# Three buffers in place of two for the unit products of a DLRM tower

### What does this kernel compute?

```python
e = jnp.stack([tbl_0[ids[:, 0]], ..., tbl_39[ids[:, 39]]], axis=1)   # 512, 40, 64
viW = jnp.einsum('bpd,pde->bpe', e[:, i_idx, :], W)                  # 780 pairs i < j
z = jnp.einsum('bpe,bpe->bp', viW, e[:, j_idx, :])
h = jnp.concatenate([z, dense_ctx], axis=1)
h = jnp.maximum(h @ W_top1 + b_top1, 0.0)                            # 796 -> 512
h = jnp.maximum(h @ W_top2 + b_top2, 0.0)                            # 512 -> 256
y = h @ W_top3                                                       # 256 -> 1
```

### What does the change do?

The ring of buffers for v products holds three where it held two. The plan, the instructions and their order stay. The number enters at the allocation, in the place that a product takes, and in the wait ahead of a product.

```diff
-V_RING = 2
+V_RING = 3
```

### What does the profiler show before the change?

The page is one execution under the profiler, slowest core; times in us unless marked ns, Lnnn a source line. Parts: engine busy times, 40 slices in busy tenths (PEclk is TensorE's granted clock), DMA queues, the critical chain, the costliest instruction groups (busy, mean ns, idle before and its releaser), DMA issues.

```text
span 361.8 us, 5339 instructions
## 1 busy us (share of the span) xinstructions
PE 318.8 (88%) x1408; PEld 111.7 (31%) x1408; DVE 297.7 (82%) x294; ACT 228.6 (63%) x1485; POOL 220.2 (61%) x181
## 2 busy tenths in 40 slices
PE   2999999999998788897999889899999896767997
PEld 1654322333322232232333323233333231212332
DVE  3986787779999999997779999997789999999530
ACT  1011000027977888996599999797589989993232
POOL 6777777777774379787448988883477630002700
PEclk9999999999999899999999999999999999996999
DMA  7691113483222122221212321220113000000000
GB/s 218 177 310 35 27 27 83 116 288 85 56 57 49 60 56 65 55 60 51 66 30 75 80 62 49 66 52 2 58 67 110 1 0 1 2 1 1 0 2 0
DMA packets 16299, 23.50 MB, mean 65 GB/s; under 512 B 4767, under 2 KB 5279, under 8 KB 16270
## 3 DMA queue, kind: packets, MB, share of 16 engines
q1 hardware_dynamic: 11918, 18.70, 16.7%
q0 software_dynamic: 4352, 4.47, 6.4%
HBM read 23.15 MB, written 0.00 MB: 64 GB/s over the span
## 4 chain that ended last, share of the span: by engine, by line
PE 82%; issue 9%; ACT 5%; DVE 2%; DMA 1%; SPq 0%; DVEq 0%; ACTq 0%
PE u_ps L705 29%; PE u_ps L709 22%; PE z_ps L727 12%; PE t_ps L650 5%; PE t_ps L644 4%; ACT s_prod L503 3%; PE t_ps L670 3%; PE z_ps L644 2%; PE u_ps L765 2%; PE u_ps L650 2%; DMA h_part<-in_tbl 1%; DVE unit_sums L598 1%; ACT c_prod L493 1%; PE u_ps L771 1%; PE t_ps L681 0%
## 5 line engine op out<-in xcount | busy, mean ns | idle before, releaser
L503 ACT ACTIVATE s_prod<-s_prod 128x64 f32<-128x64 f32 x704 | 168.8, 246 | 3.8 <-DVE s_prod L586 3.8
L451 POOL DMA_INDIRECT gathered<-in_tbl,ids_sb x128 | 122.4, 956 | 39.4 <-issue 37.2
L463 POOL TENSOR_TENSOR c_prod<-c_prod,emb 128x1024 f32<-128x1024 f32 x38 | 89.4, 2365 | 79.3 <-ACT c_prod L493 79.0
L705 PE MATMUL u_ps<-w_sb,emb 64*128 64x512 f32 x448 | 118.2, 628 | 22.0 <-issue 21.9
L503 ACT ACTIVATION_READ_ACCUMULATOR s_prod<-s_prod 128x1 f32 x704 | 135.4, 192 | 0.0
L709 PE MATMUL u_ps<-emb,w_sb 64*128 64x512 f32 x352 | 94.0, 628 | 7.6 <-issue 7.3
L591 DVE TENSOR_TENSOR v_prod<-u_ps,gathered 128x1024 f32<-128x1024 f32 x68 | 83.3, 1225 | 15.7 <-PE u_ps L705 7.3
L598 DVE TENSOR_REDUCE unit_sums<-v_prod 128x16 f32<-128x1024 f32 x68 | 82.1, 1209 | 0.0
L577 DVE TENSOR_TENSOR t_prod<-u_ps,emb 128x1024 f32<-128x1024 f32 x50 | 59.2, 1218 | 13.4 <-PE u_ps L709 13.4
L705 PEld LDWEIGHTS u_ps<-w_sb,emb 64*128 64x128 f32 x448 | 39.1, 187 | 92.6 <-issue 92.2
L586 DVE TENSOR_TENSOR s_prod<-u_ps,gathered 128x1024 f32<-128x1024 f32 x44 | 53.5, 1218 | 6.5 <-PE u_ps L705 5.6
(11 more groups left out here) (37 smaller groups left out, 81.3 us busy)
## 6 DMA issues: line engine op xcount, KB each, us to landing
w_sb<-in_w_entries SPq DMA_DIRECT2D x50, 256.0 KB, 2.7
gathered<-in_tbl,ids_sb POOLq DMA_INDIRECT x128, 2.5
w_sb<-in_w SPq DMA_DIRECT2D x1, 1792.0 KB
z_sb<-in_ids_t SPq DMA_DIRECT2D x6, 256.0 KB, 3.9
h_part<-in_tbl SPq DMA_DIRECT2D x6, 224.0 KB
gathered<-in_w SPq DMA_DIRECT2D x1, 512.0 KB, 4.2
h_part<-in_tbl SPq DMA_DIRECT2D x6, 26.0 KB
lone<-in_tbl,ids_sb POOLq DMA_INDIRECT x8, 2.4
```

Source lines behind the costliest of these rows:

```text
L451: nc.gpsimd.indirect_dma_start(out=gathered_tile(m, bt)[:, side * D:(side + 1) * D], out_offset=None, in_=tables[q], in_offset=bass.Indire ...
L463: nc.gpsimd.tensor_tensor(c_prod[:, k % C_RING, :, :], c_prod[:, k % C_RING, :, :], by, ALU.mult).then_inc(c_ready, 1)
L503: last = nc.scalar.activation(one, one, ACT.Copy, accum_out=unit_sums[:, bt, first + f:first + f + 1])
L705: nc.tensor.matmul(out, emb[rows, a, x * P:(x + 1) * P], w_sb[rows, ring, :], start=True, stop=True).then_inc(u_ready, 1)
```

### How fast was the old version?

| | before |
|---|---|
| median of 3 runs | 363.9 us (363.63 to 367.21) |
| profiled execution, time | 363.75 us |
| profiled execution, span | 361.8 us |
| TensorE busy (PE) | 318.8 us, 88% |
| VectorE busy (DVE) | 297.7 us, 82% |
| ScalarE busy (ACT) | 228.6 us, 63% |
| GpSimd busy (POOL) | 220.2 us, 61% |

### What did the forecast say?

VectorE was taken to bound the kernel from 100 to 338 us, with TensorE also near its limit in between. Gains of 4.6 and 4.5 us gave 363.9 - 9.1 = 354.8 us, predicted as 355, range 350.5 to 360.

### Faster or slower?

Faster: a run takes 3.5% less time than it did.

The kernel with three buffers takes 352.9 us (median of 4 runs, 352.38 to 353.18). The kernel before took 365.55 us beside it (median of 4 runs, 363.63 to 367.33). The ratio is 0.9653, with a 95% interval of 0.9587 to 0.972: faster by about 3.5%. Two of those four runs of the kernel before took over 367 us.

What follows compares the result with a forecast made beforehand.

Steps and rivals of the forecast that it cites:

- The mechanism and the size per product: At some 65 of 68 unit products, the wait for the sum just ahead costs about 0.21 us, at most 13.6 us.
- The rival that it named: The gap belongs to a product behind a reduction, not to the wait; kernel stays at 363 us; within 1% had 0.10.
- The sum, 9.1 us: Whole kernel: 4.6 us from both ends and 4.5 us from between, taken off 363.9 us.
- The two ends: 100 to 140 and 300 to 340 us, VectorE alone binding: 11 products each, 2.3 us each, together 4.6 us.
- The middle: The other 43 or so products, mostly between, TensorE also near its limit: half of 9 us, 4.5 us.

### Why was the prediction right, and a little too small?

**The main cause is a wait that VectorE makes on its own latest instruction.** With two buffers, a product refills what the sum right ahead of it reads, and waits for that sum to complete. It then starts 1.34 us after the sum, where a product that need not wait starts after 1.13 us: about 0.22 us (1.343 less 1.126) lost at nearly each of the 65 products that follow a sum. With three buffers kept and only the wait put back, the kernel took 364.28 us against 364.29 us before and 352.9 us with the change, and the 1.34 us were back. So neither more memory nor another turn of the buffers made it faster, but that no product waits for its neighbour.

**The mechanism and the size per product were read rightly from the trace of before.** The prediction took 0.21 us from two distances in the timeline; it was 0.22 us. The rival that it named, that a product behind a reduction starts late whatever it waits for, fell: the same reductions stand ahead of the same products, 1.13 us apart.

The Trainium skill, page "VectorE: DVE Perf Modes", section "The DRAIN you can't avoid", says that a semaphore after each of eight chained operations cost nothing extra. Every operation here signals a semaphore, in both kernels alike, so no run here tests that; what cost 0.22 us is the wait on the operation just ahead. The section's remark that a next operation that is not held starts earlier than the flush would let it agrees with the 0.09 us by which instructions overlap here without that wait (start at 115.30 us, duration 1.22 us, next start at 116.43 us).

**The sum, 9.1 us, was 2.3 us short of the 11.4 us by which the span fell (361.8 to 350.4 us).** Two terms of it were mis-sized, and what came behind the last product had no term.

- The two ends, from 100 to 140 us and from 300 to 340 us of the kernel before, with 11 products each, where VectorE alone sets the pace, were put at 2.3 us each, 4.6 us. By the starts of the products they gave 2.83 us (the first stretch fell from 55.47 to 52.64 us) and 2.84 us (the last from 35.12 to 32.28 us). Eleven products of 0.22 us make 2.4 us of each. In the first end another 0.35 us came from one s product that had waited for TensorE, whose granted clock had just been low (0.66 on average from 122 to 127 us). In the last end another 0.35 us came from one product that had started 1.70 us after its sum and now starts after 1.13 us. The granted clock was full there, 1.00 from 322 to 327 us, and the row of that product, the last one below, names no engine but VectorE; why it had been that late stays open.
- The middle, the other 43 products between, was given half of its 9 us, 4.5 us, by judgement and without a sum. By the products' starts it gave 5.27 us (159.84 to 154.57 us), and with the wait on the sum just ahead put back there alone the kernel took 357.66 us, 4.8 us more. So half was a fair guess, about a tenth low.
- Behind the last unit product another 0.8 us went, of which the part on the hardware tells.

The late s product and the late unit product of the kernel before:

```profile
129.48 1.22 DVE L586 TENSOR_TENSOR s_prod<-u_ps,gathered 128x1024 f32<-128x1024 f32 x1 [0.25 <-PE u_ps L705]
```

```profile
323.28 1.21 DVE L598 TENSOR_REDUCE unit_sums<-v_prod 128x16 f32<-128x1024 f32 x1
324.97 1.23 DVE L591 TENSOR_TENSOR v_prod<-u_ps,gathered 128x1024 f32<-128x1024 f32 x1 [0.49 <-DVE unit_sums L598]
```

(The four gains make 11.7 us. The first unit product came 0.39 us later in the trace after, at 82.98 in place of 82.59 us, which leaves the 11.4 us, to rounding.)

**Where the other half of the middle went.** At some products TensorE and not the wait came last. The timeline of VectorE at one of them, before and then after:

```profile
167.69 1.21 DVE L598 TENSOR_REDUCE unit_sums<-v_prod 128x16 f32<-128x1024 f32 x1
171.45 1.23 DVE L591 TENSOR_TENSOR v_prod<-u_ps,gathered 128x1024 f32<-128x1024 f32 x1 [2.56 <-PE u_ps L705]
```

```profile
163.65 1.21 DVE L598 TENSOR_REDUCE unit_sums<-v_prod 128x16 f32<-128x1024 f32 x1
167.74 1.23 DVE L591 TENSOR_TENSOR v_prod<-u_ps,gathered 128x1024 f32<-128x1024 f32 x1 [2.88 <-PE u_ps L705]
```

VectorE reaches this point earlier and waits longer: 2.88 us in place of 2.56 us. In all, waits for TensorE ahead of unit products rose from 12.9 to 15.6 us (7.3 + 5.6 to 8.2 + 7.4). Products that had waited for TensorE before could win nothing of their own either; two such distances stayed at 1.80 and 1.93 us. Counted over the starts of the middle, 34 of the 43 products won their 0.22 us in full, 7.4 us together. Three won 0.4 us together, three won nothing, and three lost 0.8 us to longer waits. The instructions between the products lost another 1.6 us, nearly all of it in waits for TensorE.

### What carries over to other kernels?

Look at the distance between starts, not at durations: where an engine works alternately as producer and consumer of a ring, and the refill stands right behind the read that frees the buffer, it waits for its own latest instruction. One more buffer than the order needs makes that wait old, and the gap goes. Count the refills, multiply by the gap, and take all of it where this engine alone sets the pace. Where another engine is close behind, less comes through: in this kernel it was about half.

### What did the runs show of the hardware that was not expected?

**TensorE's clock fell in stretches where TensorE was kept waiting, and in some of them others then waited for it.** The timeline of TensorE before and after, near the end of the pair products:

```profile
326.30 1.13 PE L705 MATMUL u_ps<-w_sb,emb 64*128 64x512 f32 x4 [1.25 <-issue]
328.78 2.08 PE L709 MATMUL u_ps<-emb,w_sb 64*128 64x512 f32 x4 [1.35 <-issue]
331.27 2.08 PE L709 MATMUL u_ps<-emb,w_sb 64*128 64x512 f32 x4 [0.41 <-issue]
```

```profile
318.67 1.13 PE L709 MATMUL u_ps<-emb,w_sb 64*128 64x512 f32 x4 [1.13 <-issue]
320.93 1.13 PE L709 MATMUL u_ps<-emb,w_sb 64*128 64x512 f32 x4 [1.13 <-issue]
```

Before, with 1.25 to 1.35 us of idle time between groups of four matmuls, a group went from 1.13 to 2.08 us. After, with 1.13 us between them, it stayed at 1.13 us. The windows of before show the granted clock of those moments (third number from the end), and then of the kernel with three buffers in which only the products at both ends kept the old wait:

```profile
122.00:127.00 5.00, 3.77 (x10) 1.83 (x12) 4.87 (x5) 3.80 (x25) 3.54 (x3) 0.66 0.16 56
...
322.00:327.00 5.00, 2.88 (x10) 0.96 (x10) 4.51 (x5) 4.55 (x39) 0.00 (x0) 1.00 0.00 2
327.00:332.00 5.00, 3.24 (x9) 1.06 (x8) 4.73 (x6) 1.01 (x1) 0.00 (x1) 0.60 0.00 0
```

```profile
124.00:129.00 5.00, 4.16 (x18) 1.82 (x20) 4.87 (x5) 4.41 (x27) 3.93 (x3) 1.00 0.22 61
...
326.00:331.00 5.00, 3.73 (x8) 1.08 (x8) 4.11 (x4) 1.98 (x2) 2.88 (x2) 0.66 0.00 0
```

The clock fell after the change too, but earlier, and behind idle times of 1.13 us, as a window of the kernel after shows:

```profile
296.00:300.00 4.00, 2.87 (x9) 0.97 (x8) 4.00 (x4) 4.00 (x35) 0.00 (x0) 0.71 0.01 2
```

There it cost nothing: VectorE was busy for all of the 4 us. So the idle time by itself does not tell where the clock falls, and a fall cost time here only where another engine then waited.

A mean of 0.60 or 0.66 over 5 us is part at 2.4 GHz and part at 1.2 GHz. In the first end the clock's price can be told apart: with the same waits at the same products, it fell in the kernel before and not in the one with the old wait at both ends alone, and the stretch from product 0 to product 13 took 55.47 and 55.12 us, a difference of 0.35 us. Nearly all of that is the s product shown above, which started 1.48 us after the product ahead of it in the one and 1.14 us in the other. Near the end of the pair products the drop came in the three profiles with the old wait there and not in the two without it, so the runs do not separate it from the wait itself. In the kernel before it came at about 328 us (1.00 from 326 to 328 us, 0.51 from 328 to 330 us), and the last unit products (327.46, 329.94 and 333.02 us) still stood their usual 1.34 us behind their sums, so it cost nothing up to there. Behind the last of them VectorE waited 0.96 us for two matmuls of TensorE that took 1.90 us, where the kernel after needed 1.12 us and VectorE did not wait. VectorE and then TensorE before, and TensorE after:

```profile
335.21 0.69 DVE L604 TENSOR_TENSOR h_part<-t_ps,h_part 128x512 f32<-128x512 f32 x1 [0.96 <-PE t_ps L650]
```

```profile
333.28 1.90 PE L650 MATMUL t_ps<-z_sb,w_sb 128*128 128x512 f32 x2
```

```profile
321.99 1.12 PE L650 MATMUL t_ps<-z_sb,w_sb 128*128 128x512 f32 x2
```

The 0.8 us behind the last product are the most that the fall near the end can have cost.

The page "TensorE: Matmul & The Clock Gate" of the Trainium skill, section "Part 1: The HAM clock gate", says that the clock follows how busy TensorE has lately been and has these two levels; the 1.13 and 2.08 us for four matmuls of one size agree with two levels. What decides where it falls is not settled by any run here.
